# Attention of a four-stage transformer kernel: queries prepared two slots ahead, and output projection before query projection in their shared PSUM bank

## What was changed

In slot s the queries of slot s+1 are transposed right after the first probability transposes, before the second head's scores; the output of slot s-3 is projected before the first value products; and the queries of slot s+2 are projected after the third head's scores. The negated reciprocal roots get four buffers instead of two. The keys of the next head are transposed in the last slot of a head, in banks 5 and 6, and no longer at the start of the next one in banks 0 and 2. Keys and values of the next head are projected one slot earlier. ScalarE, VectorE and GpSimd follow in the same order. The core of the diff:

```diff
@@ turns of banks 5 and 6
         for slot in range(2 * STEPS):
             if slot >= 1:
                 turns += [("p", slot - 1, kt) for kt in early(slot - 1)]
+            turns.append(("q", slot + 1))
             for j in range(SET):
-                if j == (2 if tile_of(slot) >= NT // 2 else SET - 1):
-                    turns.append(("q", slot + 1))
+                if j == 2 and slot % STEPS == STEPS - 1:
+                    turns += [("k", slot, m) for m in range(2)]
                 if slot >= 1:
                     turns += [("p", slot - 1, kt) for kt in arrivals(slot - 1, j)]
-        KV_PAIRS = dict(zip(range(11, 15), range(4)))
-        K_SCALE = 15
+        KV_PAIRS = dict(zip(range(10, 14), range(4)))
+        K_SCALE = 14
@@ gpsimd slot
                 if exists(s - 2, last):
                     divide(s - 2)
-                if exists(s + 1, last):
-                    queries(s + 1)
-                if exists(s - 2, last):
                     output_high(s - 2)
                     output_low(s - 2)
+                if exists(s + 2, last):
+                    queries(s + 2)
@@ scalar slot
+                if scored:
                     exp(s, 0)
+                if exists(s + 1, last):
+                    query_high(s + 1)
+                if scored:
                     exp(s, 1)
+                if values:
+                    prob_high(s - 1, arrivals(s - 1, 0))
                 if scored:
                     exp(s, 2)
                 if values:
                     prob_high(s - 1, arrivals(s - 1, 1))
-                if exists(s + 1, last) and big:
-                    query_high(s + 1)
+                if exists(s + 2, last):
+                    squares(s + 2)
                 if scored:
                     exp(s, 3)
+                if s == STEPS - 1 and not last:
+                    keys_high(g + 1)
@@ vector slot
+                if scored:
+                    scale_scores(s, 0)
+                if values:
+                    prob_low(s - 1, early(s - 1))
+                    row_totals(s - 1)
+                if exists(s + 1, last):
+                    query_low(s + 1)
+                if scored:
+                    scale_scores(s, 1)
...
+                if exists(s - 3, last):
+                    add_output(s - 3)
...
                 if scored:
                     scale_scores(s, 3)
+                if s == STEPS - 1 and not last:
+                    keys_low(g + 1)
+                if exists(s + 2, last):
+                    rope(s + 2)
@@ tensor slot (for slots that do not open a head)
                 if scored:
                     scores(s, 0)
                 if values:
                     for kt in early(s - 1):
                         transpose_probs(s - 1, kt)
-                if exists(s + 1, last):
-                    project(s + 1)
+                if exists(s + 1, last):
+                    transpose_queries(s + 1)
                 if scored:
                     scores(s, 1)
+                if exists(s - 3, last):
+                    output(s - 3)
                 if values:
                     weigh_values(s - 1, 0)
                 if scored:
                     scores(s, 2)
+                if exists(s + 2, last):
+                    project(s + 2)
                 if values:
                     weigh_values(s - 1, 1)
                 if scored:
                     scores(s, 3)
-                if exists(s + 1, last) and big:
-                    transpose_queries(s + 1)
-                if exists(s - 3, last):
-                    output(s - 3)
+                if s == STEPS - 1 and not last:
+                    transpose_keys(g + 1)
                 if values:
                     weigh_values(s - 1, 2)
                 if s in KV_PAIRS and not last:
-                    pe.wait_ge(y_done, g * STEPS + s - 2)
+                    pe.wait_ge(q_rope, g * STEPS + s + 3)
                     keys_values(g + 1, KV_PAIRS[s], 4)
-                if exists(s + 1, last) and not big:
-                    transpose_queries(s + 1)
                 if values:
                     weigh_values(s - 1, 3)
```

More of the change, by code:

```diff
@@ L589, in attention_stage @@
         qsum = sb("qsum", [P, SET * HD])
-        qss, qvar, nqrs = sb("qss", [P, 2, SET]), sb("qvar", [P, 2, SET]), sb("nqrs", [P, 2, SET])
+        qss, qvar, nqrs = sb("qss", [P, 2, SET]), sb("qvar", [P, 2, SET]), sb("nqrs", [P, 4, SET])
         qpow = sb("qpow", [P, SET])
@@ L670, in bank_of @@
                 return banks[key[2] % len(banks)]
-            return 5 if key[0] == "q" else 6
+            return 5 + key[2] if key[0] == "k" else 5
         def turn_bank(key):
@@ L678, in turn_before @@
             for before in reversed(turns[:turns.index(key)]):
+                if last and before[0] == "k":
+                    continue
                 if bank_of(before) == bank_of(key) and exists(before[1], last):
@@ L806, in queries @@
                     wait(q_pow, g * STEPS + s + 1)
-                    pool.tensor_scalar(nqrs[:, s % 2, :], qpow[:], -1.0, None, ALU.mult).then_inc(q_rs, 1)
+                    pool.tensor_scalar(nqrs[:, s % 4, :], qpow[:], -1.0, None, ALU.mult).then_inc(q_rs, 1)
                 def divide(s):
@@ L826, in slot @@
                 if s < 0:
-                    return queries(0)
+                    return queries(s + 2)
                 if s == K_SCALE and not last:
@@ L865, in _ @@
             key_rms(0)
+            slot(0, -2)
             slot(0, -1)
@@ L904, in squares, with keys_high @@
                                        accum_out=qss[:, s % 2, h:h + 1]).then_inc(q_sq, 1)
+                def keys_high(head):
+                    if s > 0:
+                        act.wait_ge(score_mm, g * STEPS * SET + STEPS * SET)
+                    for m in range(2):
+                        act.wait_ge(kT_mm, 2 * head + m + 1)
+                        act.activation(kT_h[:, m * HALF:(m + 1) * HALF], ps[:, 5 + m, :], ACT.Copy).then_inc(kT_hi, 1)
                 def query_high(s):
@@ L928, in prob_high @@
                         act.activation(pT_h[:, u % FBUF, :], turn_bank(("p", s, kt)), ACT.Copy).then_inc(pT_hi, 1)
+                if s < 0:
+                    if s == -2:
+                        squares(0)
+                        keys_high(0)
+                    else:
+                        query_high(0)
+                        squares(1)
+                    return
                 scored, values = exists(s, last), exists(s - 1, last)
-                big = tile_of(s) >= NT // 2
                 if values:
                     prob_high(s - 1, early(s - 1))
[L934 to L940, removed]
+                if scored:
                     exp(s, 0)
+                if exists(s + 1, last):
+                    query_high(s + 1)
+                if scored:
                     exp(s, 1)
-                else:
-                    if scored:
-                        exp(s, 0)
-                    if exists(s + 1, last):
[L947 to L951, removed]
+                if values:
+                    prob_high(s - 1, arrivals(s - 1, 0))
                 if scored:
@@ L973, in slot @@
                     values_high(g + s // STEPS)
[L975 to L981, removed]
             for p in range(NT // 2):
                 key_squares(0, p, p)
-            first_queries()
+            slot(0, -2)
+            slot(0, -1)
             for s in range(ROT):
@@ L1049, in scale_scores @@
                     dve.tensor_tensor_reduce(out=score_bank(s, hh), in0=score_bank(s, hh), in1=mask[:, S - L:S],
-                                             scale=nqrs[:, s % 2, hh:hh + 1], scalar=-MASKED, op0=ALU.add,
+                                             scale=nqrs[:, s % 4, hh:hh + 1], scalar=-MASKED, op0=ALU.add,
                                              op1=ALU.min, accum_out=nbias[:, s % 2, hh:hh + 1]).then_inc(nbias_done, 1)
@@ L1067, in add_output, with keys_low @@
                     dve.tensor_tensor(x_tok[:, t, :], ps[:, 4, 0:D], x_tok[:, t, :], ALU.add).then_inc(y_done, 1)
[L1069 to L1077, removed]
+                def keys_low(head):
+                    if s > 0:
+                        dve.wait_ge(score_mm, g * STEPS * SET + STEPS * SET)
@@ L1078, in slot @@
                     for m in range(2):
-                        dve.wait_ge(kT_hi, 2 * (g + s // STEPS) + m + 1)
-                        dve.tensor_tensor(kT_l[:, m * HALF:(m + 1) * HALF], ps[:, 2 * m, :],
+                        dve.wait_ge(kT_hi, 2 * head + m + 1)
+                        dve.tensor_tensor(kT_l[:, m * HALF:(m + 1) * HALF], ps[:, 5 + m, :],
                                           kT_h[:, m * HALF:(m + 1) * HALF].bitcast(F32), ALU.subtract)\
                            .then_inc(kT_lo, 1)
-                    if values:
-                        row_totals(s - 1)
-                        prob_low(s - 1, arrivals(s - 1, 0))
@@ L1086, in slot @@
```

(89 more changed lines are left out.)

## The computation

```python
NH, NKV, HD = 32, 4, 128
q = rms_norm((hidden @ Wq).reshape(b, s, NH, HD), q_norm_w)
k = rms_norm((hidden @ Wk).reshape(b, s, NKV, HD), k_norm_w)
v = (hidden @ Wv).reshape(b, s, NKV, HD)
q, k = apply_rope(q, k, cos, sin)
k, v = repeat each key and value head for its 8 query heads
scores = q @ k^T * HD ** -0.5, causal mask
attn = softmax(scores)            # float32
out = (attn @ v).reshape(b, s, NH * HD) @ Wo
x = layernorm(x + out)
```

## Where the time went without the edit

| What | Value |
|---|---|
| median of three runs | 1373.4 us (1370.34 to 1377.21) |
| the profiled execution: its own time, its span | 1368.77 us, 1367.0 us |
| TensorE busy over the span | 1237.8 us (91%) |
| VectorE, ScalarE, GpSimd busy | 957.4, 703.8, 639.5 us |
| TensorE busy between 500 and 600 us, and 800 and 900 us | 94.56, 91.46 us of 100 |
| mean granted TensorE clock | 0.95 |
| query transposes (L1190), first and last start | 181.9, 1024.2 us |

### One profiled run, no edit

The page is one execution under the profiler, slowest core; times in us unless marked ns, Lnnn a source line. Parts: engine busy times, 40 slices in busy tenths (PEclk is TensorE's granted clock), DMA queues, the critical chain, the costliest instruction groups (busy, mean ns, idle before and its releaser), DMA issues. The chain is left out here.

```text
span 1367.0 us, 24666 instructions
## 1 busy us (share of the span) xinstructions
PE 1237.8 (91%) x7168; PEld 1058.1 (77%) x7168; DVE 957.4 (70%) x2046; ACT 703.8 (51%) x1860; POOL 639.5 (47%) x664
## 2 busy tenths in 40 slices
PE   6789869999989999998999998999997899999995
PEld 5657747888877887877878877788886688888885
DVE  3857547666666766666667565776774699999997
ACT  3012236566546656555556554665663455555552
POOL 0500036455644655663656554565543245555552
PEclk9858879999999999999999998999998699999998
DMA  9200101110110111110111101101100211111100
GB/s 281 84 0 1 47 1 24 40 48 16 23 49 17 25 58 24 24 47 16 25 57 25 24 17 47 22 20 24 25 25 17 84 48 46 46 46 46 46 12 31
DMA packets 37039, 53.23 MB, mean 39 GB/s; under 512 B 12368, under 2 KB 21392, under 8 KB 35888
## 3 DMA queue, kind: packets, MB, share of 16 engines
q1 hardware_dynamic: 36912, 51.75, 14.0%
HBM read 50.55 MB, written 1.18 MB: 38 GB/s over the span
## 5 line engine op out<-in xcount | busy, mean ns | idle before, releaser
L1049 DVE CUSTOM_DVE_ANT_0 ps<-ps,a_mask,a_nqrs 128x128 f32<-128x128 f32 (+7 forms) x256 | 207.7, 819 | 134.6 <-PE ps L52 114.8
L918 ACT ACTIVATE a_probs<-ps,a_nbias 128x128 f32<-128x128 f32 (+7 forms) x256 | 190.8, 746 | 200.0 <-DVE a_nbias L1049 199.2
L1061 DVE TENSOR_TENSOR a_pT_l<-ps,a_pT_h 128x512 fp32r<-128x512 f32 x288 | 185.1, 684 | 57.6 <-ACT a_pT_h L928 55.9
L928 ACT ACTIVATE a_pT_h<-ps 128x512 fp32r<-128x512 f32 x288 | 156.1, 600 | 57.1 <-PE ps L1215 57.0
L50 PE MATMUL ps<-a_kT_h,a_qT_h 128*128 128x512 f32 (+3 forms) x384 | 137.4, 358 | 43.8 <-ACT a_probs L918 27.5
L1215 PE MATMUL ps<-ident,a_probs 128*128 128x128 f32 x1152 | 158.0, 279 | 5.7 <-ACT a_probs L918 5.5
L1402 POOL TENSOR_TENSOR m_act_l<-m_act_f,m_act_h 128x512 fp32r<-128x512 f32 x64 | 82.8, 1294 | 146.8 <-ACT m_act_h L1460 146.8
L1215 PEld LDWEIGHTS ps<-ident,a_probs 128*128 128x128 f32 x1152 | 136.3, 144 | 17.3 <-ACT a_probs L918 6.8
L812 POOL TENSOR_TENSOR a_oT<-a_oT,a_recip 128x512 f32<-128x512 f32 x64 | 99.6, 1557 | 95.4 <-ACT a_oT L971 75.4
L50 PEld LDWEIGHTS ps<-a_kT_h,a_qT_h 128*128 128x128 f32 x384 | 73.2, 191 | 82.2 <-ACT a_probs L918 39.4
L52 PE MATMUL ps<-a_kT_h,a_qT_l 128*128 128x512 f32 (+3 forms) x384 | 134.4, 350 | 0.0
(11 more groups left out here) (209 smaller groups left out, 3207.3 us busy)
## 6 DMA issues: line engine op xcount, KB each, us to landing
a_recip<-recip_rows SPq DMA_DIRECT2D x64, 256.0 KB, 3.6
m_raw<-in_m_w SPq DMA_DIRECT2D x32, 385.0 KB, 3.0
a_wset<-in_a_wset SPq DMA_DIRECT2D x8, 1024.0 KB, 5.3
r_xT<-in_xT SPq DMA_DIRECT2D x1, 1024.0 KB, 5.7
x_tok<-in_x SPq DMA_DIRECT2D x1, 1024.0 KB, 9.5
f_quant<-in_f_up_q SPq DMA_DIRECT2D x1, 1024.0 KB, 11.9
f_scale<-in_f_up_scale SPq DMA_DIRECT2D x2, 512.0 KB, 11.6
f_quant<-in_f_down_q SPq DMA_DIRECT2D x1, 1024.0 KB, 13.9
```

The lines of the kernel that those rows point to most:

```text
L918: act.activation(probs[:, s % 2, h, 0:L], score_bank(s, h), ACT.Exp, scale=-1.0, bias=nbias[:, s % 2, h:h + 1], accum_out=total[:, s % 2, ...
L928: act.activation(pT_h[:, u % FBUF, :], turn_bank(("p", s, kt)), ACT.Copy).then_inc(pT_hi, 1)
L1049: dve.tensor_tensor_reduce(out=score_bank(s, hh), in0=score_bank(s, hh), in1=mask[:, S - L:S], scale=nqrs[:, s % 2, hh:hh + 1], scalar=-MA ...
L1061: dve.tensor_tensor(pT_l[:, u % FBUF, :], turn_bank(("p", s, kt)), pT_h[:, u % FBUF, :].bitcast(F32), ALU.subtract).then_inc(pT_lo, 1)
```

## Measured

Change in run time: +4.5%.

The changed kernel took 1434.36 us (median of 4 runs, 1432.49 to 1435.25) against 1371.87 us (1369.64 to 1377.21): a ratio of 1.0448, with a 95% interval of 1.0413 to 1.0482. It is 62 us slower; the prediction was 1389 us, and its range ended at 1420.

The account below looks back on a forecast made before the run. TensorE was taken to bound attention; 70 us of new bank 5 waits, less 28 absorbed, 17 for queries and 9 at head changes, gave +16 us, so 1389 us, range 1352 to 1420.

Parts of the forecast that it names:

- Only attention changes, TensorE bounds it, and its own gaps count: Attention, about 180 to 1040 us: TensorE busy 91 to 97 us of every 100, so only its gaps and new waits count.
- Queries prepared earlier remove some 17 us of waiting: Attention: TensorE's waits for queries' low half, output addition and rotated queries nearly all go, about 17 us when scaled.
- The query transposes wait about 1.1 us a slot for bank 5, 70 us gross: After the early probability transposes: both need bank 5 and nothing covers the gap, about 1.1 us a slot, 70 us gross.
- A later TensorE finds exponentials ready, which absorbs 28 us: Attention: TensorE's 20.0 us of waits for exponentials, 28 us over the stage, can be absorbed.
- Smoother head changes win 9 us: Three head changes: moving key transposes out of the score banks saves some 3 us each, 9 us.
- The way to the other side: Slots after a large tile: bank 5 wait nearer 0.3 us, 20 us in all, wholly absorbed; time about 1350 us.
- The rival that the slot's end, stripped of its fill, was the cost: Slot's end: output projection and query transposes no longer cover the last exponentials' latency; no size or chance of its own given.

## Looking back

### Why the prediction was wrong

The main cause of the 62 us is one new wait. TensorE transposes the first probabilities into PSUM bank 5 and then at once wants the same bank for the queries, while ScalarE and VectorE still have to split what lies in it. The changed kernel stood there 80.1 us in 62 slots. Added by itself to the kernel before, the same wait (76.7 us) cost 86 us. In the changed kernel, a choice of banks that halved it to 41.0 us, with no instruction moved, took the time from 1434.4 to 1406.0 us, and with the query transposes also one step later 3.0 us of it were left and the time was 1381.7 us.

Point by point:

- *Only attention changes, TensorE bounds it, and its own gaps count.* Right: attention grew from 865 to 929 us, the stretches around it kept 180 and 322 us.
- *Queries prepared earlier remove some 17 us of waiting.* Right: without the stage's start the three waits fell from 8.3 + 5.1 + 3.8 = 17.2 us to 0.3 us. At the start, where the kernel before stood 7.8 us for its first queries, the changed kernel stood 5.4 us for the keys, 0.6 us for their low half and 3.6 us for queries, 1.8 us more in all.
- *The query transposes wait about 1.1 us a slot for bank 5, 70 us gross.* Right in mechanism and nearly in size: 80.1 us in 62 slots, 1.29 us on average.
- *A later TensorE finds exponentials ready, which absorbs 28 us.* This step failed. The waits for exponentials fell only from 27.5 + 5.5 = 33.0 us to 23.5 us, and the head changes account for all of that: there the kernel before stood 1.83 and 2.76 us three times, 13.8 us in all. Everywhere else the waits for exponentials rose from 19.2 to 23.5 us. The size of the new wait did not matter either: in four kernels of the new order, with 80.1, 41.0, 30.1 and 3.0 us of waiting for bank 5, the wait of the probability transposes for exponentials was 23.5, 24.3, 23.6 and 24.2 us. In the kernel before with the wait added it was 27.6 us in front of the scores, against 27.5. A TensorE that stands early in a slot also issues the scores behind that point later, so their exponentials come later too; that chain was read from the program and fits these rows. The sum also used some waits twice: three of 2.76 us at the head changes are part of the 20.0 us from which the 28 were scaled, and the next step takes them off again.
- *Smoother head changes win 9 us.* Right, 3.0 us at each of three. The kernel before stood there for exponentials, and the clock fell behind the stand, so that 16 transposes took 3.50 us:

```profile
393.94 3.50 PE L1215 MATMUL ps<-ident,a_probs 128*128 128x128 f32 x16 [1.83 <-ACT a_probs L918]
404.36 0.46 PE L50 MATMUL ps<-a_kT_h,a_qT_h 128*128 128x128 f32 x1 [2.76 <-ACT a_probs L918]
```

  The changed kernel has neither stand, and a new one of 1.59 us for the keys' low halves; the same transposes took 1.93 us:

```profile
412.46 0.33 PE L50 MATMUL ps<-a_kT_h,a_qT_h 128*128 128x128 f32 x1 [1.59 <-DVE a_kT_l L1074]
412.85 1.93 PE L1215 MATMUL ps<-ident,a_probs 128*128 128x128 f32 x16
```

- *Left out:* key and value projections now wait, in the same slot, for the rotation of the queries two slots ahead: 17.5 us in 12 slots.
- *Left out:* TensorE's busy time, which was 9.5 us lower. The granted clock at the first head change was 0.83 in the kernel before and 1.00 in the changed one:

```profile
390.00:410.00 20.00, 15.40 (x84) 13.73 (x84) 11.69 (x29) 8.77 (x29) 7.56 (x9) 0.83 0.17 28
402.00:422.00 20.00, 17.03 (x112) 14.88 (x111) 12.17 (x28) 11.19 (x36) 9.91 (x11) 1.00 0.30 81
```

  At the other two it was 0.83 over 20 us and 0.78 over 23 us, against 1.00 and 1.00. As an estimate, 0.17 x 20 + 0.17 x 20 + 0.22 x 23 = 12 us of clock were lost there and no longer are, enough for the 9.5 us; no run tested it.

With the measured terms the sum is 80.1 (bank 5) + 4.3 (exponentials outside the head changes) - 9.0 (head changes) - 16.9 (queries) + 17.5 (rotation) + 1.8 (the stage's start) - 3.0 (small ones) = 75 us more of waits. TensorE stood 73.5 us more and was busy 9.5 us less, which leaves the 64 us by which attention grew. The sum predicted was 16. It lacked, for the most part, the 28 us of absorption that did not come, the 17.5 us left out and the 10 us by which the wait for bank 5 was taken too small; the 9.5 us of busy time, left out too, took some of that back.

The way to the other side, that behind a large tile (640 to 1024 keys, its first four units transposed at once) the wait is nearer 0.3 us since later units are still being transposed, did not hold: there it was 1.30 to 1.46 us, because the unit in bank 5 was the third of four. It does hold when bank 5 gets the first unit: behind a large tile the wait was then 0.26 us at most. But only half of the slots follow a large tile, so even so 41.0 us were left, and not 20.

The rival that the slot's end, stripped of its fill, was the cost fell: with the output projection put back at the slot's end the kernel took 1446.0 us. Open stays whether preparing queries two slots ahead can win. Three orders that freed bank 5 otherwise each stood 37 to 93 us at another hand-over to VectorE: the query transposes behind the output projection (1435.6 us), the query projection ahead of them (1445.0 us), and the transposed queries in bank 4 (1459.1 us). That looking two slots ahead costs of itself is neither shown nor ruled out. The best order measured, with the other choice of banks and the query transposes one step later, is still 0.8% slower than the kernel before.

### What to carry to other kernels

Where a PSUM bank is emptied by two engines in turn, count the time from TensorE's last write to the second engine's end, the work ahead of it in that engine's queue included, and put at least that much TensorE work between two users of the bank, or let the unit that is emptied first use the bank that is wanted next. Don't offset a new wait against an old one of the same engine unless the old one's releaser runs on while the engine stands. Moving the instruction that waits may only move the wait: of four such moves here, three stood 37 to 93 us at the next hand-over. A wait that is covered in one order says what its cover is worth: look for it before moving the cover.

### What the runs showed of the hardware

A stand costs more than its own length when the granted clock falls behind it, as at the head changes above. With the query projection moved ahead of the query transposes TensorE stood 2.55 us for an exponential, and the matmuls behind it ran slower:

```profile
643.23 1.97 PE L1217 MATMUL ps<-ident,a_probs 128*128 128x128 f32 x8 [2.55 <-ACT a_probs L928]
644.85 0.78 PE L50 MATMUL ps<-a_wset_h,xT_h 128*128 128x512 f32 x1
```

Eight transposes took 1.97 us, where eight took 1.03 us in the changed kernel, and the first matmul of the query projection 0.78 us, where one took 0.47 us in the kernel before. The granted clock of the 4 us from 643 was 0.63 (part at 1.2 GHz, part at 2.4 GHz), of the 13 us behind them 1.00:

```profile
643.00:647.00 4.00, 3.77 (x16) 3.36 (x17) 1.97 (x5) 2.63 (x7) 2.87 (x3) 0.63 0.50 209
647.00:660.00 13.00, 11.35 (x75) 9.62 (x73) 7.80 (x17) 7.06 (x21) 4.63 (x6) 1.00 0.07 22
```

The Trainium skill, page "TensorE: Matmul & The Clock Gate", Part 1, says that the clock gate passes half the pulses to an idle array and all of them to a busy one; these rows agree. Not every stand has this price: in the changed kernel TensorE stood 62 times for bank 5, 0.98 to 1.73 us each, and the granted clock in attention was 0.99.

TensorE's busy time in attention was not the same in all orders of the same matmuls: 804.17 us in the kernel before, 794.68 us in the changed kernel, and 829.60 us with the query projection moved ahead. In the last the mean granted clock was 0.97, against 0.98 in the kernel before. A hundredth of 943 us is some 9 us (an estimate), so most of those 25 us has another cause, which no run here shows.
